# A graph-attention kernel on Trainium2: 13 of the 64 neighbour-sum steps moved into two later passes, 43 instead of 21 query tiles formed on TensorE, and an offset table loaded 32 entries at a time

## The chip, the cores and the metric

The kernel runs on one core of a Trainium2 chip (trn2), as one program with one launch. The metric is the device time of that core in microseconds (us). The inputs are fixed: 2048 nodes with 512 features, a 2048 x 2048 adjacency matrix, 10000 edge pairs, 8 heads of 64.

## The reference, cut to what matters

```python
# layer 0: dense graph attention and an MLP, then residual and layer norm
att = softmax(where(adj > 0, leaky_relu(e_src + e_dst), NEG))      # [8, 2048, 2048]
h = elu(att @ Wh)
x = layernorm(x + mlp(h))                                           # called x1 below
# layer 1: attention over 10000 given pairs, cut down to the pairs in adj
sub, obj = rel_pair_index[:, 0], rel_pair_index[:, 1]
q = (x[sub] @ Wq.T + bq).reshape(-1, 8, 64)
k = (x[obj] @ Wk.T + bk).reshape(-1, 8, 64)
att = ((q * k).sum(-1) / sqrt(64)).T
scores = zeros(8, n, n).at[:, sub, obj].set(att)                    # -inf off adj, 1e-7 on the diagonal
x = layernorm(x + (softmax(scores, axis=2).sum(axis=0) / 8) @ x)
```

In layer 1 nearly all scores are zero. A row of the result is therefore a common coefficient times the plain sum of the node's neighbours (adj @ x1), plus a correction for each of the 10000 edges, plus the diagonal.

## The kernel before, in words

The change lies in layer 1, in the last 440 us of the program. There x1 and its projections q and k lie in DRAM (`x1_dram`, `q_dram`, `k_dram`), and the edges are sorted by the node tile (128 nodes) of their subject, in `ST` = 94 edge tiles of up to 128 edges, in chunks of `CH` = 8 (`CHUNKS` = 12; the last has 6). Each engine follows an order that is written out by hand.

**The gather stage (about 810 to 1051 us).** POOL fetches for each edge tile the k rows (L563) and, for most tiles, the q rows (L568), 128 rows of 2 KB in each indirect DMA. The rows fall into rings of `RING` = 4 buffers (`k_rows`, `q_rows`), and the fetch for tile t waits (`rows_used`) until tile t-4 is used. For the 21 tiles of `Q_TILES` (places `Q_POS` = 3 and 7 of each chunk from the second on) no q rows are gathered. There SP loads the 128 rows of q of one node tile (L487, two buffers `q_node`; it waits for `q_spread`, that is, until the spread two back is done), and TensorE multiplies them by a one-hot matrix (`spread_queries`, L815), which spreads them over the edges into PSUM. This "spread" waits for the one-hot matrix, the node tile and, by `rows_used`, for the tile of two spreads back. DVE multiplies k and q rows (L1436), sums by head (L1438), and once in each chunk, behind tile 4 of it, builds the one-hot matrices of the next chunk (`one_hot`, L1418, 128 x 1024). TensorE transposes these (`one_hot_transposed`, L805), ScalarE copies them out (L1107, L1110), and at a chunk's end `guard_sums` (L786) adds 8 small products of the chunk before.

**The neighbour sums.** In between TensorE computes adj @ x1 in 64 steps (`neighbour_sums`, L769), each of 12 matmuls with 512 columns, in four groups of 16 steps. A group fills banks 0 to 3 of PSUM. The next group starts only when ScalarE has copied these out (`neighbours_kept`, L1116, four copies). Two steps stand ahead of the chunks, `FILL` = (2, 1, 1, 1) puts five into each chunk, and the last two stand ahead of the last `guard_sums`:

```python
for place, units in enumerate(FILL):
    step = sums(units)
    if place == 1 and c + 1 < CHUNKS:
        one_hot_transposed(c + 1)
    elif place % 2 == 0 and spreads:
        spread_queries(spreads.pop(0))
```

**Three passes over the 94 edge tiles** follow on TensorE, of one small matmul for each tile: the limits (L848, softmax shifts by node spread over the edges), the segments (L862, exponentials summed by node), and the coefficients (L875). The column of each matmul depends on the tile's node tile, a number that is read from `k_off` into registers by `node_tiles` (L776), 8 entries in one load. Behind the limits DVE and ScalarE form exponentials in two parts (L1481 to L1490, `p_ready`), for which the segments wait. Behind the segments a chain of DVE operations (L1494 to L1513) forms the coefficients' table.

**The end.** POOL gathers x1 rows (L584) for the edge tiles into a ring of 26 places: from the 15th on (`FREE_SCORES`) these lie where only a finished neighbour sum leaves room (`ax_ps`), and from the 27th on each waits for a final matmul (L887, `fin_ps`). SP reads x1 back into `xs` (L491) behind the last neighbour sum, since `xs` shares its place with the parts of x1 that the sums read. DVE adds the products up (L1558), and the second layer norm ends the program.

Of the kernel before, what the change touches and what calls it, by code (L numbers as in the profile page):

```python
# [51 lines left out]
RING = 4  # L52


def build(nc, a):
    ds = bass.ds
    with ExitStack() as ctx:
# [144 lines left out]
        k_rows = [arena[:, 6144 + 512 * u:6656 + 512 * u] for u in range(RING)]  # L202
        q_rows = [arena[:, 8192 + 512 * u:8704 + 512 * u] for u in range(RING)]
# [30 lines left out]
        ObF = [tab[:, 5488 + 256 * u:5488 + 256 * u + 256].rearrange("p (t e) -> p t e", e=P) for u in range(2)]  # L234
# [103 lines left out]
        k_in = [sem(f"k_in{u}") for u in range(RING)]  # L338
        q_in = [sem(f"q_in{u}") for u in range(RING)]
# [11 lines left out]
        x1_back = sem("x1_back")  # L351
# [15 lines left out]
        FILL = (2, 1, 1, 1)  # L367
        Q_POS = (3, 7)
        Q_TILES = [c * CH + p for c in range(1, CHUNKS) for p in Q_POS if c * CH + p < ST]
        Q_ROWS = [t for t in range(ST) if t not in Q_TILES]  # L370
        WB = 5

# [3 lines left out]
        def _(sp):  # L376
# [114 lines left out]
            sp.wait_ge(ax_ps, 4 * NB)  # L491
            sp.dma_start(xs, x1_dram.rearrange("(t p) n -> p t n", p=P)).then_inc(x1_back, 16)
# [10 lines left out]
        def _(pool):  # L503
# [56 lines left out]
            for t in range(ST):  # L560
                if t >= RING:
                    pool.wait_ge(rows_used, t - RING + 1)
                nc.gpsimd.indirect_dma_start(  # L563
                    out=k_rows[t % RING], out_offset=None, in_=k_dram,
                    in_offset=bass.IndirectOffsetOnAxis(ap=srt[:, t, 1:2], axis=0)).then_inc(k_in[t % RING], 16)
                if t in Q_ROWS:
                    g = Q_ROWS.index(t) % RING
                    nc.gpsimd.indirect_dma_start(  # L568
                        out=q_rows[g], out_offset=None, in_=q_dram,
                        in_offset=bass.IndirectOffsetOnAxis(ap=srt[:, t, 0:1], axis=0)).then_inc(q_in[g], 16)  # L570
# [18 lines left out]
        def _(pe):  # L589
# [171 lines left out]
            def neighbour_sums(step):  # L761
# [4 lines left out]
                for i in range(4):  # L766
# [4 lines left out]
                    if j == NT - 1:  # L771
                        last.then_inc(ax_ps, 1)

            def node_tiles(c):

                _, vals = nc.values_load_multi_w_load_instructions(  # L776
                    k_off[0:1, c * CH:(c + 1) * CH], engines=[mybir.EngineType.PE], min_val=0, max_val=KW * (NT - 1),
                    skip_runtime_bounds_check_because="the table is clamped to the last node tile")
                return vals

            def guard_sums(c):
                pe.wait_ge(sort_step, 4)
                pe.wait_ge(e1_ready, c + 1)
                ks = node_tiles(c)
                for k in range(min(CH, ST - c * CH)):
                    last = mm(ps[:, 4, ds(ks[k], H)], Ob[:, c * CH + k, :], e1b[:, c * CH + k, :], start=False, stop=False,  # L786
# [38 lines left out]
            for c in range(CHUNKS):  # L825
                spreads = [n for n, t in enumerate(Q_TILES) if t // CH == c]
                for place, units in enumerate(FILL):
                    step = sums(units)
                    if place == 1 and c + 1 < CHUNKS:
                        one_hot_transposed(c + 1)  # L830
                    elif place % 2 == 0 and spreads:
                        spread_queries(spreads.pop(0))
                if c:
                    guard_sums(c - 1)
            step = sums(3)
            guard_sums(CHUNKS - 1)
            step = sums(NB * NT)
# [3 lines left out]
            ks_next = node_tiles(0)  # L841
            for c in range(CHUNKS):
                ks = ks_next
                for k in range(min(CH, ST - c * CH)):
                    if k == 3:
                        ks_next = node_tiles((c + 1) % CHUNKS)
                    t = c * CH + k
                    last = mm(ps[:, 6 + t // 64, (t % 64) * H:(t % 64 + 1) * H], ObT[:, t, :], m_b[:, ds(ks[k], H)],  # L848
                              start=(t % 64 == 0), stop=True, skip_group_check=True)
                if c in (7, CHUNKS - 1):  # L850
                    last.then_inc(stat_pe, 1)

# [15 lines left out]
            for c in range(CHUNKS):  # L868
                ks = ks_next
                for k in range(min(CH, ST - c * CH)):  # L870
                    if k == 3 and c < CHUNKS - 1:
                        ks_next = node_tiles(c + 1)
# [738 lines left out]
```

## Time and profile before

| | |
|---|---|
| median of 3 runs | 1250.3 us (1247.65 to 1250.79) |
| the profiled execution's own time | 1248.13 us |
| its span, first to last instruction | 1246.4 us |
| mean granted clock of TensorE | 0.928 of 2.4 GHz |
| TensorE matmul busy | 1085.4 us (87%) |
| DVE busy | 858.1 us (69%) |
| POOL busy | 654.8 us (53%) |
| ScalarE busy | 328.2 us (26%) |
| end of the last neighbour sum | 1051.3 us |
| first matmul of limits, segments, coefficients | 1056.6, 1079.4, 1105.6 us |
| first final matmul | 1126.8 us |

All times are from the start of the span. "idle before" is the time for which an engine did nothing just ahead of an instruction, and the arrow names what ended it; "issue" means that nothing in the profile held it. A clock of 1.00 is 2.4 GHz and one of 0.50 is 1.2 GHz; matmul ends are modelled, so the distance from one start to the next is the time that one takes.

### The profile page before, as it was taken

The numbers are of one execution on the slowest core, as the hardware profiler recorded it, in microseconds if no ns is written. First come the engines' busy times: TensorE is split into PE (matmuls) and PEld (weight loads), VectorE is DVE, ScalarE is ACT, GpSimd is POOL, SyncE is SP. The second block draws the span as 40 slices with busy tenths as digits, with TensorE's granted clock in tenths as the row PEclk, the third lists the DMA queues.
The fourth block names the chain that finished last, engine by engine and source line by source line (L and its number), as shares of the span: only waits on it lengthen the run. The fifth ranks groups of instructions, "written<-read, shape, count | busy, mean of one in ns | idle before, by whom it ended". The sixth has DMA issues, their size and how long they took to land.

```text
span 1246.4 us, 14042 instructions
## 1 busy us (share of the span) xinstructions
PE 1085.4 (87%) x3645; PEld 523.6 (42%) x3665; DVE 858.1 (69%) x1489; ACT 328.2 (26%) x539; POOL 654.8 (53%) x602
## 2 busy tenths in 40 slices
PE   3998599999999999999998999877888887659981
PEld 2565454444444444444443444433434333434420
DVE  4822579999999999999758455576666664157765
ACT  1266730020002101100277333310101112033434
POOL 0022344445888887880057770077777777305770
PEclk9999579999999999999999999988989999558996
DMA  8555401111011011001220232267776777604674
GB/s 253 204 223 219 159 18 27 27 33 26 26 42 27 26 26 34 27 26 34 76 69 10 77 115 102 110 179 218 219 219 210 232 212 217 228 9 143 209 207 150
DMA packets 73376, 145.42 MB, mean 117 GB/s; under 512 B 27527, under 2 KB 28756, under 8 KB 70774
## 3 DMA queue, kind: packets, MB, share of 16 engines
q0 software_dynamic: 31168, 68.85, 19.0%
q1 hardware_dynamic: 34934, 71.66, 16.5%
q10 hardware_dynamic: 7232, 4.40, 1.2%
q8 instruction: 20, 0.33, 0.1%
q14 instruction: 22, 0.18, 0.0%
HBM read 127.52 MB, written 17.33 MB: 116 GB/s over the span
## 4 chain that ended last, share of the span: by engine, by line
PE 76%; DVE 7%; POOL 6%; issue 5%; ACT 4%; DMA 2%; SPq 0%; ACTq 0%; DVEq 0%; POOLq 0%
PE ps L689 35%; PE ps L746 9%; PE ps L887 7%; PE ps L769 6%; PE ps L620 5%; POOL arena L563 3%; POOL arena L568 2%; PE ps L697 2%; PE ps L729 2%; DMA arena<-q_dram,srt 1%; PE ps L862 1%; PE ps L622 1%; PE ps L848 1%; ACT arena L929 1%; PE ps L636 1%
## 5 line engine op out<-in xcount | busy, mean ns | idle before, releaser
L689 PE MATMUL ps<-arena 128*128 128x512 f32 x1024 | 441.4, 594 | 1.6 <-DVE arena L1286 1.6
L1286 DVE SCALAR_TENSOR_TENSOR arena<-arena,q_col,adjT 128x512 f32<-128x512 f32 x512 | 372.5, 749 | 38.7 <-PE ps L689 3.6
L689 PEld LDWEIGHTS ps<-arena 128*128 128x128 f32 x1024 | 195.1, 191 | 247.4 <-issue 159.1
L532 POOL DMA_INDIRECT t_dram<-eid,tidx x80 | 91.6, 1145 | 207.4 <-DMA t_dram<-eid,tidx 145.3
L769 PE MATMUL ps<-U,adjT 128*128 128x512 bf16 x495 | 155.4, 394 | 6.4 <-ACT adjT L1116 5.6
L563 POOL DMA_INDIRECT arena<-k_dram,srt x94 | 97.2, 1034 | 98.4 <-DMA k_dram<-arena 63.5
L548 POOL DMA_INDIRECT s_dram<-pay,addr x80 | 86.1, 1076 | 94.8 <-DVE addr L1340 70.8
L541 POOL DMA_INDIRECT ef<-in_adj,fn_i x80 | 105.6, 1321 | 25.8 <-issue 25.8
L538 POOL DMA_INDIRECT t_got<-t_dram,tidx x80 | 104.0, 1300 | 25.5 <-issue 24.1
L746 PE MATMUL ps<-WT,arena 128*128 128x512 f32 x256 | 114.3, 600 | 3.1 <-ACT arena L1063 3.1
L769 PE MATMUL ps<-arena,adjT 128*128 128x512 bf16 x253 | 99.7, 394 | 0.5 <-issue 0.2
L568 POOL DMA_INDIRECT arena<-q_dram,srt x73 | 77.1, 1056 | 22.3 <-issue 22.3
L1558 DVE TENSOR_TENSOR adjT<-ps,adjT 128x512 f32 x94 | 65.0, 692 | 28.2 <-PE ps L887 16.4
L769 PEld LDWEIGHTS ps<-U,adjT 128*128 128x128 fp8e4 x512 | 50.1, 101 | 71.5 <-issue 18.4
L1436 DVE TENSOR_TENSOR adjT<-arena 128x512 f32<-128x512 f32 x73 | 50.3, 689 | 40.0 <-DMA arena<-q_dram,srt 39.6
L996 ACT ACTIVATE den<-arena 128x512 f32 (+1 forms) x17 | 10.7, 631 | 250.8 <-DVE arena L1266 250.8
L584 POOL DMA_INDIRECT arena<-x_dram,srt x66 | 62.9, 953 | 21.8 <-issue 13.4
L746 PEld LDWEIGHTS ps<-WT,arena 128*128 128x128 f32 x256 | 48.0, 192 | 58.1 <-issue 58.1
L1438 DVE TENSOR_REDUCE WT<-adjT 128x8 f32<-128x512 f32 x94 | 64.5, 686 | 3.2
L887 PE MATMUL ps<-arena,WT 128*128 128x512 f32 x132 | 60.3, 603 | 4.7 <-ACT WT L1152 3.0
L620 PE MATMUL ps<-arena 128*128 128x512 f32 x128 | 60.7, 618 | 1.5 <-ACT arena L904 1.5
L1371 DVE TENSOR_TENSOR arena<-ps,bqk 128x512 f32<-128x512 f32 x32 | 22.1, 692 | 56.5 <-PE ps L746 56.5
(286 smaller groups left out, 1166.0 us busy)
## 6 DMA issues: line engine op xcount, KB each, us to landing
arena<-in_adj SPq DMA_DIRECT2D x16, 1024.0 KB, 5.3
arena<-r_dram SPq DMA_DIRECT2D x32, 256.0 KB, 3.2
arena<-q_dram SPq DMA_DIRECT2D x21, 256.0 KB, 3.8
adjT<-f_dram SPq DMA_DIRECT2D x4, 1280.0 KB, 8.0
arena<-in_x SPq DMA_DIRECT2D x16, 256.0 KB, 3.1
den<-rden_dram ACTq DMA_DIRECT2D x32, 128.0 KB, 2.9
U<-in_x SPq DMA_DIRECT2D x2, 2048.0 KB, 9.6
x_dram<-arena SPq DMA_DIRECT2D x16, 256.0 KB, 2.1
```

The costliest lines, as they stand in the source:

```text
L532: nc.gpsimd.indirect_dma_start(out=t_dram, out_offset=bass.IndirectOffsetOnAxis(ap=tidx[:, t:t + 1], axis=0), in_=eid[:, t:t + 1], in_offs ...
L538: nc.gpsimd.indirect_dma_start(out=t_got[:, t:t + 1], out_offset=None, in_=t_dram, in_offset=bass.IndirectOffsetOnAxis(ap=tidx[:, t:t + 1] ...
L541: nc.gpsimd.indirect_dma_start(out=adj_got[:, t:t + 1], out_offset=None, in_=adj_flat, in_offset=bass.IndirectOffsetOnAxis(ap=fn_i[:, t:t ...
L548: nc.gpsimd.indirect_dma_start(out=s_dram, out_offset=bass.IndirectOffsetOnAxis(ap=addr[:, t:t + 1], axis=0), in_=pay[:, t, :], in_offset= ...
L563: nc.gpsimd.indirect_dma_start(out=k_rows[t % RING], out_offset=None, in_=k_dram, in_offset=bass.IndirectOffsetOnAxis(ap=srt[:, t, 1:2], a ...
L568: nc.gpsimd.indirect_dma_start(out=q_rows[g], out_offset=None, in_=q_dram, in_offset=bass.IndirectOffsetOnAxis(ap=srt[:, t, 0:1], axis=0)) ...
L620: mm(ps[:, 4 + u, :], xT[u][:, k * P:(k + 1) * P], W_in[:, k, :], start=(k == 0), stop=(k == KT - 1))
L689: mm(ps[:, 2 * v + u, :], Us[u][:, j, :], Pw[j % NP_BUF], start=(j == 0), stop=(j == NT - 1)).then_inc(P_free, 1)
L746: last = mm(ps[:, 4 + w, :], x1T[u][:, k * P:(k + 1) * P], wT[k], start=(k == 0), stop=(k == KT - 1))
L769: last = mm(ps[:, i, :], adj8[:, j, (4 * g + i) * P:(4 * g + i + 1) * P], rhs, start=(j == 0 and part == 0), stop=(j == NT - 1 and part == 2))
L887: mm(ps[:, t % 8, :], W[t % WR], x_rows[t % XR], start=True, stop=True).then_inc(fin_ps, 1)
L1286: v.scalar_tensor_tensor(out=Pw[j % NP_BUF], in0=r_b[u], scalar=q_col[:, j, ds(hp * 2 + u, 1)], in1=adjT[:, j, ds(b * BLK, BLK)], op0=ALU.max,
```

## The change

1. `FILL` becomes (1, 1, 1, 1): 48 of the neighbour-sum steps stand in the chunks, two ahead of them and one behind, 51 in all. Six stand in the limits pass, behind chunks 0, 2, 4, 6, 8 and 10 (`FILL_LIMITS`), and seven in the segments pass, behind chunks 0, 1, 3, 4, 6, 7 and 9 (`FILL_SEGMENTS`).
2. `Q_POS` becomes (1, 3, 5, 7): 43 query tiles come from TensorE, 51 from gathers, where it was 21 and 73. SP loads 43 node tiles.
3. The one-hot matrices of the next chunk are built behind tile 3, where it was tile 4, and their transposes now stand right behind the spread for place 3.
4. Five buffers of k rows and three of q rows, where it was four and four. A q gather waits for the gathered tile three back.
5. `node_tiles` loads 32 entries, 3 times for each pass. The next load no longer stands inside a chunk, but ahead of the pass's own first matmul and of its chunks 4 and 8.
6. The read back of x1 into `xs` goes in four quarters, three of them behind `parts_free`, which counts blocks of four steps of the last group.
7. ScalarE copies the last group out behind the exponentials of the limits, not ahead of the logarithm.

```diff
--- before.py
+++ after.py
-RING = 4
+KR, QR = 5, 3
...
-        k_rows = [arena[:, 6144 + 512 * u:6656 + 512 * u] for u in range(RING)]
-        q_rows = [arena[:, 8192 + 512 * u:8704 + 512 * u] for u in range(RING)]
+        k_rows = [arena[:, 6144 + 512 * u:6656 + 512 * u] for u in range(KR)]
+        q_rows = [arena[:, 8704 + 512 * u:9216 + 512 * u] for u in range(QR)]
...
-        FILL = (2, 1, 1, 1)
-        Q_POS = (3, 7)
+        FILL = (1, 1, 1, 1)
+        FILL_LIMITS, FILL_SEGMENTS = (0, 2, 4, 6, 8, 10), (0, 1, 3, 4, 6, 7, 9)
+        Q_POS = (1, 3, 5, 7)
         Q_TILES = [c * CH + p for c in range(1, CHUNKS) for p in Q_POS if c * CH + p < ST]
         Q_ROWS = [t for t in range(ST) if t not in Q_TILES]
         WB = 5
+        LD = 32
...
-            sp.wait_ge(ax_ps, 4 * NB)
-            sp.dma_start(xs, x1_dram.rearrange("(t p) n -> p t n", p=P)).then_inc(x1_back, 16)
+            x1_view = x1_dram.rearrange("(t p) n -> p t n", p=P)
+            for q in range(4):
+                if q < 3:
+                    sp.wait_ge(parts_free, q + 1)
+                else:
+                    sp.wait_ge(ax_ps, 4 * NB)
+                sp.dma_start(xs[:, 4 * q:4 * q + 4, :], x1_view[:, 4 * q:4 * q + 4, :]).then_inc(x1_back, 16)
...
-                if t >= RING:
-                    pool.wait_ge(rows_used, t - RING + 1)
+                if t >= KR:
+                    pool.wait_ge(rows_used, t - KR + 1)
                 nc.gpsimd.indirect_dma_start(
-                    out=k_rows[t % RING], out_offset=None, in_=k_dram,
-                    in_offset=bass.IndirectOffsetOnAxis(ap=srt[:, t, 1:2], axis=0)).then_inc(k_in[t % RING], 16)
+                    out=k_rows[t % KR], out_offset=None, in_=k_dram,
+                    in_offset=bass.IndirectOffsetOnAxis(ap=srt[:, t, 1:2], axis=0)).then_inc(k_in[t % KR], 16)
                 if t in Q_ROWS:
-                    g = Q_ROWS.index(t) % RING
+                    g = Q_ROWS.index(t)
+                    if g >= QR:
+                        pool.wait_ge(rows_used, Q_ROWS[g - QR] + 1)
                     nc.gpsimd.indirect_dma_start(
-                        out=q_rows[g], out_offset=None, in_=q_dram,
-                        in_offset=bass.IndirectOffsetOnAxis(ap=srt[:, t, 0:1], axis=0)).then_inc(q_in[g], 16)
+                        out=q_rows[g % QR], out_offset=None, in_=q_dram,
+                        in_offset=bass.IndirectOffsetOnAxis(ap=srt[:, t, 0:1], axis=0)).then_inc(q_in[g % QR], 16)
...
+                if g == NB - 1 and j % 4 == 3 and j < NT - 1:
+                    last.then_inc(parts_free, 1)
...
-                    k_off[0:1, c * CH:(c + 1) * CH], engines=[mybir.EngineType.PE], min_val=0, max_val=KW * (NT - 1),
+                    k_off[0:1, c * LD:(c + 1) * LD], engines=[mybir.EngineType.PE], min_val=0, max_val=KW * (NT - 1),
...
+            guard_tiles = []
 
             def guard_sums(c):
                 pe.wait_ge(sort_step, 4)
                 pe.wait_ge(e1_ready, c + 1)
-                ks = node_tiles(c)
+                if c % (LD // CH) == 0:
+                    guard_tiles.extend(node_tiles(c // (LD // CH)))
                 for k in range(min(CH, ST - c * CH)):
-                    last = mm(ps[:, 4, ds(ks[k], H)], Ob[:, c * CH + k, :], e1b[:, c * CH + k, :], start=False, stop=False,
+                    last = mm(ps[:, 4, ds(guard_tiles[c * CH + k], H)], Ob[:, c * CH + k, :], e1b[:, c * CH + k, :], start=False, stop=False,
...
                 for place, units in enumerate(FILL):
                     step = sums(units)
+                    if spreads:
+                        spread_queries(spreads.pop(0))
                     if place == 1 and c + 1 < CHUNKS:
                         one_hot_transposed(c + 1)
-                    elif place % 2 == 0 and spreads:
-                        spread_queries(spreads.pop(0))
                 if c:
                     guard_sums(c - 1)
-            step = sums(3)
+            step = sums(1)
             guard_sums(CHUNKS - 1)
-            step = sums(NB * NT)
 
             pe.wait_ge(stat_dve, 2)
             pe.wait_ge(obT_sb, CHUNKS)
-            ks_next = node_tiles(0)
             for c in range(CHUNKS):
-                ks = ks_next
+                if c % (LD // CH) == 0:
+                    ks = node_tiles(c // (LD // CH))
                 for k in range(min(CH, ST - c * CH)):
-                    if k == 3:
-                        ks_next = node_tiles((c + 1) % CHUNKS)
                     t = c * CH + k
-                    last = mm(ps[:, 6 + t // 64, (t % 64) * H:(t % 64 + 1) * H], ObT[:, t, :], m_b[:, ds(ks[k], H)],
+                    last = mm(ps[:, 6 + t // 64, (t % 64) * H:(t % 64 + 1) * H], ObT[:, t, :], m_b[:, ds(ks[t % LD], H)],
                               start=(t % 64 == 0), stop=True, skip_group_check=True)
                 if c in (7, CHUNKS - 1):
                     last.then_inc(stat_pe, 1)
+                if c in FILL_LIMITS:
+                    step = sums(1)
...
                 if c % 8 == 0:
                     pe.wait_ge(p_ready, c // 8 + 1)
-                ks = ks_next
+                if c % (LD // CH) == 0:
+                    ks = node_tiles(c // (LD // CH))
                 for k in range(min(CH, ST - c * CH)):
-                    if k == 3:
-                        ks_next = node_tiles((c + 1) % CHUNKS)
                     t = c * CH + k
-                    last = mm(ps[:, 4, ds(ks[k], 25)], Ob[:, t, :], p25[:, t, :], start=False, stop=False,
+                    last = mm(ps[:, 4, ds(ks[t % LD], 25)], Ob[:, t, :], p25[:, t, :], start=False, stop=False,
                               skip_group_check=True)
+                if c in FILL_SEGMENTS:
+                    step = sums(1)
...
-            if done // NT < NB:
-                neighbours_kept(NB)
...
+            neighbours_kept(NB)
             act.wait_ge(stat_dve, 3)
             act.wait_ge(ax_ev, 4 * NB)
...
-                    if t % CH == 4 and c + 1 < CHUNKS:
+                    if t % CH == 3 and c + 1 < CHUNKS:
```

How instructions stand on TensorE in the middle of a chunk: `L815`/`L829` is the spread, `L805`/`L819` the transposes, `L769`/`L778` the neighbour sums. Before:

```order
L815 MATMUL ps<-arena,WT 128x512 [waits rows_used,node_in0,obF_sb]
L769 MATMUL ps<-U,adjT 128x512 x2
L769 MATMUL ps<-arena,adjT 128x512
...
L805 MATMUL ps<-identb,arena 128x128 [waits obT_sb,ob_ready]
L805 MATMUL ps<-identb,arena 128x128 x7
```

With the change:

```order
L829 MATMUL ps<-arena,WT 128x512 [waits rows_used,node_in1,obF_sb]
L819 MATMUL ps<-identb,arena 128x128 [waits obT_sb,ob_ready]
L819 MATMUL ps<-identb,arena 128x128 x7
L778 MATMUL ps<-U,adjT 128x512 x2
L778 MATMUL ps<-arena,adjT 128x512
...
L829 MATMUL ps<-arena,WT 128x512 [waits rows_used,node_in0,obF_sb]
```

The step that stood between the spread for place 3 and the transposes is gone from there. On POOL, in the middle of the gathers (k rows and q rows), before:

```order
L563 DMA arena<-k_dram,srt 128x512 [waits rows_used]
L568 DMA arena<-q_dram,srt 128x512
L563 DMA arena<-k_dram,srt 128x512 [waits rows_used] x2
L568 DMA arena<-q_dram,srt 128x512
```

With the change:

```order
L570 DMA arena<-k_dram,srt 128x512 [waits rows_used] x2
L577 DMA arena<-q_dram,srt 128x512 [waits rows_used]
```

Twelve gathers stand in a chunk, where it was fourteen, and the q gathers have a wait of their own. At the start of the limits pass on TensorE (`ISA` takes the column from a register), before:

```order
L776 TENSOR_LOAD k_off [waits obT_sb,stat_dve]
L848 ISA
L848 MATMUL ps<-WT,adjT 128x8
...
L776 TENSOR_LOAD k_off
L848 ISA
```

With the change:

```order
L787 TENSOR_LOAD k_off [waits obT_sb,stat_dve]
L859 ISA
L859 MATMUL ps<-WT,adjT 128x8
...
L778 MATMUL ps<-U,adjT 128x512 x2
L778 MATMUL ps<-arena,adjT 128x512
...
L859 ISA
L859 MATMUL ps<-WT,adjT 128x8
```

The second load stood three matmuls into the first chunk. Now the first chunk runs through, a step of neighbour sums follows, and then two chunks.

## Rows read from the trace of the kernel before

**Rows 1.** Busy time by stretch: us, busy (instructions) by engine, PEclk, DMA share, GB/s.

```profile
831.40:1025.20 193.80, 163.92 (x774) 75.17 (x791) 123.38 (x190) 23.32 (x42) 147.12 (x142) 0.94 0.71 217
...
1079.40:1099.30 19.90, 12.86 (x94) 9.75 (x94) 1.20 (x4) 0.00 (x0) 2.85 (x3) 0.50 0.15 42
```

**Rows 2.** Groups of POOL, 831.4 to 1025.2: busy us, mean ns | idle before.

```profile
L563 POOL DMA_INDIRECT arena<-k_dram,srt x80 | 83.0, 1038 | 28.1 <-issue 22.2 <-DVE WT L1438 5.8
L568 POOL DMA_INDIRECT arena<-q_dram,srt x62 | 65.7, 1059 | 18.9 <-issue 18.9
```

**Rows 3.** Timeline of TensorE around one chunk: start us, us, instruction [idle before].

```profile
862.33 0.34 PE L786 MATMUL ps<-WT,arena 128*128 128x8 bf16 x8
862.53 0.59 PE L769 MATMUL ps<-U,adjT 128*128 128x512 bf16 x2
...
867.71 1.02 PE L815 MATMUL ps<-arena,WT 128*128 128x512 f32 x2
868.57 0.59 PE L769 MATMUL ps<-U,adjT 128*128 128x512 bf16 x2
...
872.76 0.62 PE L805 MATMUL ps<-identb,arena 128*128 128x128 bf16 x8 [1.44 <-DVE arena L1418]
873.22 0.59 PE L769 MATMUL ps<-U,adjT 128*128 128x512 bf16 x2
```

**Rows 4.** Timeline of DVE in the same chunk, tiles 3 and 4 of it.

```profile
868.84 0.69 DVE L1436 TENSOR_TENSOR adjT<-arena,ps 128x512 f32<-128x512 f32 x1 [1.57 <-PE ps L815]
...
870.16 0.68 DVE L1436 TENSOR_TENSOR adjT<-arena 128x512 f32<-128x512 f32 x1
...
871.48 1.22 DVE L1418 TENSOR_TENSOR arena<-biota,arena 128x1024 bf16<-128x1024 f32 x1
```

**Rows 5.** Timeline of TensorE: two waits, and what follows each of them.

```profile
939.87 0.38 PE L769 MATMUL ps<-U,adjT 128*128 128x512 bf16 x1 [2.19 <-ACT adjT L1116]
...
946.52 1.02 PE L815 MATMUL ps<-arena,WT 128*128 128x512 f32 x2
...
987.35 0.62 PE L805 MATMUL ps<-identb,arena 128*128 128x128 bf16 x8 [3.37 <-DVE arena L1418]
988.02 0.38 PE L769 MATMUL ps<-U,adjT 128*128 128x512 bf16 x1
...
992.08 1.02 PE L815 MATMUL ps<-arena,WT 128*128 128x512 f32 x2
```

**Rows 6.** One line's instructions, ns min/median/max: the table loads; then SP's node tiles.

```profile
L776 PEldq TENSOR_LOAD <-k_off x48: 587/592/793, 857.3 to 1122.7; - x48
...
DMA to landing us min/median/max: 2.9/3.8/4.6
```

**Rows 7.** Timelines of ScalarE, DVE and TensorE between the last sum and the limits.

```profile
1051.29 2.05 ACT L1116 COPY adjT<-ps 128x512 f32<-128x512 f32 x4 [4.56 <-PE ps L769]
1053.36 1.28 ACT L1135 ACT_TABLE_LOAD   x1
1054.65 0.31 ACT L1135 ACTIVATE WT<-WT 128x128 f32<-128x128 f32 x1
...
1051.42 0.29 DVE L1474 TENSOR_SCALAR WT<-ps 128x128 f32<-128x128 f32 x1 [5.17 <-PE ps L786]
1054.99 0.29 DVE L1476 TENSOR_SCALAR WT<-WT 128x128 f32<-128x128 f32 x1 [3.29 <-ACT WT L1135]
...
1056.63 0.44 PE L848 MATMUL ps<-WT,adjT 128*128 x3 [5.25 <-DVE WT L1478]
```

**Rows 8.** Timelines of TensorE and DVE in and behind the passes.

```profile
1061.08 1.10 PE L848 MATMUL ps<-WT,adjT 128*128 x8 [0.59 <-issue]
...
1076.44 2.05 PE L853 MATMUL ps<-zero 128*128 128x512 f32 x2
...
1109.19 0.61 DVE L1532 TENSOR_TENSOR WT<-ps,WT 128x432 f32<-128x432 f32 x1 [3.00 <-PE ps L875]
...
1126.84 3.78 PE L887 MATMUL ps<-adjT,WT 128*128 128x512 f32 x4 [1.91 <-DVE WT L1536]
```

More of the change, by code:

```diff
@@ L233, in build @@
         v_tmp = tab[:, 6512:6656]
-        ObF = [tab[:, 5488 + 256 * u:5488 + 256 * u + 256].rearrange("p (t e) -> p t e", e=P) for u in range(2)]
+        ObF = [tab[:, 5488 + 512 * u:6000 + 512 * u].rearrange("p (t e) -> p t e", e=P) for u in range(2)]
         g_prod = [tab[:, w:w + 432] for w in (2400, 2832)]
@@ L337, in build @@
         hi_done, r1_ready, mid_done, lo_done = sem("hi_done"), sem("r1_ready"), sem("mid_done"), sem("lo_done")
-        k_in = [sem(f"k_in{u}") for u in range(RING)]
-        q_in = [sem(f"q_in{u}") for u in range(RING)]
+        k_in = [sem(f"k_in{u}") for u in range(KR)]
+        q_in = [sem(f"q_in{u}") for u in range(QR)]
         node_in = [sem(f"node_in{u}") for u in range(2)]
@@ L350, in build @@
         ax_ps, ax_ev = sem("ax_ps"), sem("ax_ev")
-        x1_back = sem("x1_back")
+        x1_back, parts_free = sem("x1_back"), sem("parts_free")
         stat_dve, stat_act, stat_pe = sem("stat_dve"), sem("stat_act"), sem("stat_pe")
@@ L868, in _ @@
             for c in range(CHUNKS):
-                ks = ks_next
+                if c % (LD // CH) == 0:
+                    ks = node_tiles(c // (LD // CH))
                 for k in range(min(CH, ST - c * CH)):
-                    if k == 3 and c < CHUNKS - 1:
-                        ks_next = node_tiles(c + 1)
                     t = c * CH + k
@@ L875, in _ @@
                     last = mm(ps[:, g if g < 4 else g + 2, (t % 16) * KW:(t % 16) * KW + 27], ObT[:, t, :],
-                              T27[:, ds(ks[k], 27)], start=(t % 16 == 0), stop=True, skip_group_check=True)
+                              T27[:, ds(ks[t % LD], 27)], start=(t % 16 == 0), stop=True, skip_group_check=True)
                 if c % 2:
@@ L1107, in one_hot_copied @@
                     nc.scalar.copy(ObF[c % 2][:, 0:n, :],
-                                   psb[:, 6, :].rearrange("p (t e) -> p t e", e=P)[:, Q_POS[0]:CH:Q_POS[-1] - Q_POS[0], :][:, 0:n, :]
+                                   psb[:, 6, :].rearrange("p (t e) -> p t e", e=P)[:, 1:CH:2, :][:, 0:n, :]
                                    ).then_inc(obF_sb, 1)
@@ L1425, in scores @@
                 for t in range(c * CH, done):
-                    u = t % RING
-                    dve.wait_ge(k_in[u], 16 * (t // RING + 1))
+                    u = t % KR
+                    dve.wait_ge(k_in[u], 16 * (t // KR + 1))
                     if t in Q_TILES:
@@ L1433, in scores @@
                         g = Q_ROWS.index(t)
-                        dve.wait_ge(q_in[g % RING], 16 * (g // RING + 1))
-                        q_tile = q_rows[g % RING]
+                        dve.wait_ge(q_in[g % QR], 16 * (g // QR + 1))
+                        q_tile = q_rows[g % QR]
                     v.tensor_tensor(prod[t % 2], k_rows[u], q_tile, ALU.mult).then_inc(prod_ready, 1)
@@ L1520, in residual @@
                 if i == 0:
-                    dve.wait_ge(x1_back, 16)
+                    dve.wait_ge(x1_back, 64)
                 dve.wait_ge(r_scaled, i + 1)
```

## The prediction

> **What bounds the kernel now.** I read the busy times by stretch first, then the groups and timelines of the gather stage, then the stretch between the last neighbour sum and the first final matmul. From the transposes at 831.4 to those at 1025.2, ten chunks take 193.8 us, 19.4 us each [rows 1]. POOL is busy 147.1 us there [rows 1], but each gather also has a gap ahead of it: 83.0 + 65.7 busy and 22.2 + 18.9 of "issue" are 189.8 us for 142 gathers, 1.34 us each, and only 5.8 us are waits [rows 2]. So **POOL sets the pace**: 14 gathers x 1.34 = 18.8 us for a chunk. TensorE would do with less. A neighbour step takes 2.59 us (862.53 to 867.71 are two), a spread 0.86, eight transposes 0.46, a chunk's guard products 0.20 [rows 3]. That is 5 x 2.59 + 2 x 0.86 + 0.66 = 15.3 us a chunk, and the rest is waiting for the one-hot matrices (1.44 us in this chunk, 3.37 in another) or for ScalarE [rows 3, 5]. The two passes behind hardly use TensorE: 94 matmuls of 8 or 25 columns each, in 19.8 us (1056.63 to 1076.44) [rows 7, 8] and 19.9 us at a clock of 0.50 [rows 1], because eight take 1.1 us and a table load adds 0.59 [rows 8].
>
> **The gather stage after the change.** The bounds by engine first. POOL: 12 gathers x 1.34 = 16.0 us a chunk. TensorE: 4 x 2.59 + 4 x 0.86 + 0.66 = 14.5 us. DVE is busy 123.4 / 10 = 12.3 us [rows 1]. None of these is the bound; a **loop through two engines** is. The spread for place 3 releases DVE for tile 3; DVE multiplies, reduces and then builds the next one-hot matrices; and the transposes now stand directly behind that spread. DVE starts 0.27 us behind the spread's end at 868.57, tile 3 takes until 870.16 (1.32), and from the start of one_hot (871.48) to the transposes (872.76) pass 1.28 [rows 3, 4]. Sum: 2.87 us in which TensorE has nothing ahead of it. Before, a step (2.59) and the fourth tile's 1.32 lay in between, hence 1.44 of waiting. So a chunk takes 14.46 + 2.87 = **17.3 us**. ScalarE's copies of a finished group (2.05 us) [rows 7], for which TensorE waited 2.19 us at 939.87 [rows 5], now run beside that wait, in all but the last chunk.
>
> What a wait of 2.87 us does to the clock is the unknown. Behind 3.37 us the next step took 988.02 to 992.08 = 4.06 us, 1.47 more than at full clock; behind 2.19 us two steps took 939.87 to 946.52 = 6.65, again 1.47 more; behind 1.44 us nothing was lost [rows 3, 5]. The bounds are 0 and 1.5 us a chunk. The waits of 2.19 and 3.37 are on both sides of 2.87, and both lost, so I take it for seven chunks of ten: 173.3 + 7 x 1.5 = 183.8 us, **10.0 us less** than 193.8 (5.5 less with all slow, 20.5 with none).
>
> From the last transposes (1025.2) to the end of the last sum (1051.3) are 26.2 us. There will be 7 steps, 5 spreads, transposes and 3 guard products (18.1 + 4.3 + 0.5 + 0.6) and a wait for the copies of the third group (2.05 less a spread, 1.2): 24.7, **1.4 less**. Gather stage: -11.4.
>
> The rings cost nothing in this sum. POOL may run five k tiles ahead, and a tile takes DVE about 2.2 us, so the 3.8 us of landing are covered by some 6. A node tile may be loaded when the spread two back is done, and the next use is two spreads later: at the nearest place 2.59 + 0.20 + 0.86 + 2.59 = 6.2 us, against a landing of 3.8, at most 4.6 [rows 6]. If that cover is gone, it is the third rival. SP has 22 more of these loads, but its queue holds nothing else then, and the same bytes leave POOL's queue.
>
> **Between the last sum and the limits.** Now ScalarE copies the last group (2.05), loads a table (1.28) and only then takes the logarithm, so that DVE goes on at 1054.99, though it had finished its part at 1051.71 [rows 7]. With the copies moved away the table can be loaded early: 1051.71, a logarithm of 0.31, a hop or two of 0.03: 1052.1. **-2.9 us**. The copies' new place, behind the exponentials, hides under the steps of the two passes, and SP's four quarters of x1 land under the 10 us that DVE still needs behind the segments.
>
> **The table load** of 32 entries is in no row. 8 entries take 0.59 us [rows 6]; 32 take between 0.6 and 4 x 0.59 = 2.4. I take 1.2, nearer to the one load that it is than to the four it replaces. Three are exposed, at the head of each pass. The Trainium skill (DMA: Bandwidth & Descriptors, Latency and other measured facts) calls about 600 ns a floor for such a load; by that, 32 entries would take 0.6, and this sum would fall by 1.8 us. Its Runtime: NRT & Kernel Launch (Instruction fetch mechanics) gives some 200 ns for a register loaded from HBM, which speaks against loads of 32; the trace does not agree for this table, since eight took 0.59 us.
>
> **Limits pass.** Before: 1056.63 to 1076.44, 19.8 us. After: the first chunk as now (1.1), six steps (15.5), and 86 small matmuls that can be issued while a step runs. How fast those go is seen at the guard products, which stand behind steps: eight in 0.20 us [rows 3], so 2.2 in all. The start is at 1.2 GHz behind an idle 3 us; taking 1.5 for it [rows 5] and some more for the thinly filled first chunk gives 2.5 for it. The second and third load hide in the lead that the steps give. Sum 21.3, and 0.7 for what isn't quite hidden: 22. With the head's load 0.6 dearer than now: **+2.8**.
>
> **Segments pass.** The wait for the exponentials, from the last small matmul to 1079.4 (some 3 us) [rows 1, 8], stays, and nothing covers it. Its first table load used to be done by then, so +1.2. Then 1.1 + 7 x 2.59 + 2.2 + 2.5 = 23.9, against 1079.4 to 1099.3 = 19.9 [rows 1]: +4.0. Together **+5.2**.
>
> **Coefficients and end.** The head's load (1.2) replaces two inner ones (1.2) ahead of DVE's first product; from there DVE sets the pace (1109.19 to the first final matmul at 1126.84) [rows 8], so 0. POOL can fetch x1 rows 15 to 26 only when the last sum is done, now about 2 us ahead of the end of the segments: 12 x 1.34 = 16 us, while the final matmuls start 27 us behind it. The end's length is as before: 0.
>
> Sum: -11.4 - 2.9 + 2.8 + 5.2 = **-6.3 us** against the profiled execution's 1248.1, so 1241.8; this execution stood 2.2 us under the median of 1250.3, so the forecast is **1244 us**. About 0.3% (3.75 us) is what a measurement of this kernel can tell from no change.
>
> **Rivals.**
> First, as forecast, with three to ten slow chunks and a load of 0.6 to 1.6 us: 1237 to 1250, chance 0.53; 0.39 of it is faster by over 0.3% and 0.14 within.
> Second, a wait of 2.87 us leaves the clock at 2.4 GHz: 10.5 us less, and up to 2 less in the passes, about 1232. For it speaks that the whole chunk is otherwise full; against it the two losses above [rows 5]. Chance 0.16.
> Third, the new spreads come late: a node tile or a gathered row lands in over 6.2 us since the transfers are packed more densely (a share of 0.71 now) [rows 1]. From 2 us more for each chunk the gain of the stage is gone: -1.4 - 2.9 + 8.0 gives 1254, and at 3 us 1264. Against it: longest landing 4.6. Chance 0.15, of it 0.09 slower.
> Fourth, **the other side: the small matmuls of the two passes are not hidden behind the steps**. If TensorE's sequencer takes up each only when the step is over, they keep 1.1 us for eight, 0.135 each against 0.025: 172 x 0.11 = 19 us more, and the four inner loads 5: 1244 + 24 = 1268. It decides from 10 us on, that is, where eight cost more than about 0.65 us. Against it speak the guard products, whose first table load began at 857.3, 5 us ahead of its matmuls at 862.33 [rows 3, 6]: the sequencer was that far ahead. The Trainium skill's page TensorE: Matmul & The Clock Gate (Architectural detail) gives that queue 64 entries; a step and sixteen small matmuls with their weight loads are 56, so it sides with the rows. Chance 0.09.
> Fifth, the load costs by the entry, 2.4 us: 3 x 1.2 more at the heads and some 3 in the passes, 1250. That is what the page on the runtime would lean to. Chance 0.07, within 0.3%.
>
> Faster 0.39 + 0.16 = 0.55; same 0.14 + 0.06 + 0.07 = 0.27; slower 0.09 + 0.09 = 0.18. The range, 1230 to 1258, takes in the first, second and fifth and the near half of the third; the forecast's own is 1237 to 1250.
>
> **What would show it.** Right: chunks of 17.3 or 18.8 us between transposes, each with a wait of about 2.9 us for DVE L1418's successor ahead of them and clock dips behind; POOL with gaps for `rows_used`; the last chunk's end near 1040; the logarithm 0.1 us behind its operand; limits and segments of 22 and 24 us with clocks near 0.9, and table loads of 0.6 to 1.6. Wrong: waits of TensorE for DMA ahead of the spreads, runs of eight small matmuls that still take 1.1 us behind a step, a table load over 2 us, or a final phase longer than 119.6 us from its first matmul.

## The result

The changed kernel takes 1241.9 us (median of 6 runs, 1239.5 to 1244.1) where the kernel before took 1248.3; the ratio is 0.9948 with a 95% interval of 0.9928 to 0.9969. The profiled execution took 1242.9 us, with a span of 1241.2. Against the profiled execution of before that is 5.2 us less, against the median 6.4 less.

The stages of the two traces, in us, with what the prediction gave each:

| stretch | before | after | change | predicted |
|---|---|---|---|---|
| up to the second transposes | 831.4 | 830.9 | -0.5 | 0 |
| ten chunks | 193.8 | 181.3 | -12.5 | -10.0 |
| from there to the last guard products | 26.2 | 25.0 | -1.2 | -1.4 |
| wait ahead of the limits | 5.3 | 3.9 | -1.4 | -2.3 |
| limits | 19.9 | 23.7 | +3.8 | +2.2 |
| wait ahead of the segments | 2.9 | 5.0 | +2.2 | +1.2 |
| segments | 20.0 | 25.0 | +5.0 | +4.0 |
| wait ahead of the coefficients | 6.2 | 8.4 | +2.2 | +1.2 |
| coefficients to the first final matmul | 21.2 | 19.2 | -2.0 | -1.2 |
| final matmuls and end | 119.6 | 118.7 | -0.9 | 0 |

Busy time by stretch of the changed kernel: the ten chunks, the limits, the segments. The columns are those of [rows 1].

```profile
830.90:1012.20 181.30, 151.38 (x709) 69.18 (x709) 122.28 (x191) 23.50 (x38) 129.79 (x125) 0.96 0.77 234
1041.10:1064.90 23.80, 23.28 (x167) 11.94 (x168) 0.69 (x2) 0.63 (x1) 5.65 (x6) 0.86 0.47 147
1069.90:1094.90 25.00, 24.98 (x178) 12.70 (x178) 0.00 (x0) 0.31 (x1) 0.07 (x1) 0.89 0.14 43
```

TensorE's granted clock in the passes is 0.86 to 0.89, where [rows 1] had 0.50 in the segments. In the ten chunks POOL is busy 129.8 us instead of 147.1. Its groups there show that it now waits for tiles to be used (18.0 us, the "DVE WT L1450"), where it had 5.8 us of that [rows 2]:

```profile
L570 POOL DMA_INDIRECT arena<-k_dram,srt x82 | 88.9, 1085 | 37.5 <-issue 19.5 <-DVE WT L1450 18.0
L577 POOL DMA_INDIRECT arena<-q_dram,srt x43 | 42.4, 985 | 14.3 <-issue 14.3
```

What it waits for is the loop that the prediction described. Timeline of DVE (first fence) and TensorE (second) in one chunk, from the spread for place 3 on, to be held against [rows 3, 4]:

```profile
886.60 0.69 DVE L1448 TENSOR_TENSOR adjT<-arena,ps 128x512 f32<-128x512 f32 x1 [0.72 <-PE ps L829]
887.33 0.69 DVE L1450 TENSOR_REDUCE WT<-adjT 128x8 f32<-128x512 f32 x1
887.93 1.22 DVE L1430 TENSOR_TENSOR arena<-biota,arena 128x1024 bf16<-128x1024 f32 x1
```

```profile
885.47 1.02 PE L829 MATMUL ps<-arena,WT 128*128 128x512 f32 x2
889.20 0.62 PE L819 MATMUL ps<-identb,arena 128*128 128x128 bf16 x8 [2.71 <-DVE arena L1430]
889.66 0.59 PE L778 MATMUL ps<-U,adjT 128*128 128x512 bf16 x2
...
892.25 1.02 PE L829 MATMUL ps<-arena,WT 128*128 128x512 f32 x2
```

From the end of the spread (886.33, 2.87 before the transposes) DVE multiplies, reduces and builds, and TensorE has nothing to do. The transposes of the twelve chunks start at 817.69, 830.92, 851.21, 871.88, 889.20, 906.58, 923.90, 942.91, 960.23, 977.55, 994.87 and 1012.19: seven of the ten distances are 17.32 or 17.38 us, one is 19.01, and the first two 20.3 and 20.7.

What the table loads cost now, and how the passes begin; the loads, then TensorE's timeline at the heads of the limits and the segments, at the third load of the limits, and in the coefficients:

```profile
L787 PEldq TENSOR_LOAD <-k_off x12: 2127/2133/2327, 856.4 to 1113.7; - x12
```

```profile
1041.12 1.19 PE L859 MATMUL ps<-WT,adjT 128*128 x8 [3.89 <-issue]
...
1057.40 0.34 PE L859 MATMUL ps<-WT,adjT 128*128 x8
1058.01 1.12 PE L859 MATMUL ps<-WT,adjT 128*128 x8 [0.26 <-issue]
...
1069.89 1.08 PE L874 MATMUL ps<-WT,arena 128*128 128x25 bf16 x8 [4.07 <-DVE WT L1502]
...
1103.27 4.17 PE L888 MATMUL ps<-WT,adjT 128*128 x32 [8.37 <-issue]
1109.55 3.57 PE L888 MATMUL ps<-WT,adjT 128*128 x26 [2.11 <-issue]
```

A load of 32 entries takes 2.13 us, not the 1.2 that the sum took, and at each head it is exposed. Behind a neighbour step eight small matmuls have a span of 0.34 us as shown (0.20 from start to next start, at 1075.60 in the segments), and the eight behind the third load again take 1.1: while a step runs, TensorE's sequencer gets ahead of the matmuls, and the load uses up that lead. The second load does the same at 1050.42, where sixteen take 1.40 us from start to next start and not the 0.40 of the sixteen at 1054.41. In the coefficients each of the two inner loads stands as an idle 2.11 us (the view's window ends inside the second run of 32 matmuls).

ScalarE and DVE between the last guard product and the limits, against [rows 7]: the table load of ScalarE now lies 2 us ahead of the logarithm, which starts as its operand is there, and DVE goes on 0.38 us behind.

```profile
1034.22 1.28 ACT L1146 ACT_TABLE_LOAD   x1
1037.59 0.31 ACT L1146 ACTIVATE WT<-WT 128x128 f32<-128x128 f32 x1 [2.09 <-DVE WT L1486]
...
1037.93 0.33 DVE L1488 TENSOR_SCALAR WT<-WT 128x128 f32<-128x128 f32 x1 [0.38 <-ACT WT L1146]
```

### The profile page after: what moved, and what is told of

Same layout as the page of the kernel before. It is cut to its first block, busy times and chain, and to the rows that moved or that the text cites. A ratio compares the mean times of both kernels' runs of the same rounds, so it can differ in the third digit from the quotient of the medians.

```text
span 1241.2 us, 14183 instructions
## 1 busy us (share of the span) xinstructions
PE 1089.0 (88%) x3709; PEld 520.4 (42%) x3709; DVE 856.4 (69%) x1489; ACT 330.9 (27%) x539; POOL 631.2 (51%) x580
## 3 DMA queue, kind: packets, MB, share of 16 engines
HBM read 127.52 MB, written 17.33 MB: 117 GB/s over the span
## 4 chain that ended last, share of the span: by engine, by line
PE 82%; DVE 8%; ACT 3%; issue 3%; DMA 2%; POOL 1%; SPq 0%; ACTq 0%; DVEq 0%; POOLq 0%
PE ps L698 36%; PE ps L778 12%; PE ps L755 9%; PE ps L900 7%; PE ps L629 5%; PE ps L829 3%; PE ps L706 2%; PE ps L738 2%; DVE arena L1430 1%; PE ps L631 1%; PE ps L645 1%; DVE adjT L1535 1%; ACT arena L942 1%; DVE adjT L1448 1%; POOL arena L570 1%
## 5 line engine op out<-in xcount | busy, mean ns | idle before, releaser
L778 PE MATMUL ps<-U,adjT 128*128 128x512 bf16 x512 | 160.8, 397 | 1.3 <-ACT adjT L1129 1.3
L570 POOL DMA_INDIRECT arena<-k_dram,srt x94 | 101.0, 1075 | 103.5 <-DMA k_dram<-arena 61.6
L778 PE MATMUL ps<-arena,adjT 128*128 128x512 bf16 x256 | 101.0, 394 | 0.0
L778 PEld LDWEIGHTS ps<-U,adjT 128*128 128x128 fp8e4 x512 | 49.4, 101 | 65.3 <-issue 20.5
L1448 DVE TENSOR_TENSOR adjT<-arena,ps 128x512 f32<-128x512 f32 x43 | 29.6, 688 | 54.9 <-PE ps L829 53.6
L1450 DVE TENSOR_REDUCE WT<-adjT 128x8 f32<-128x512 f32 x94 | 64.5, 686 | 3.2
L577 POOL DMA_INDIRECT arena<-q_dram,srt x51 | 50.6, 992 | 20.6 <-issue 16.4
```

The lines of the kernel that those rows point to most:

```text
L570: nc.gpsimd.indirect_dma_start(out=k_rows[t % KR], out_offset=None, in_=k_dram, in_offset=bass.IndirectOffsetOnAxis(ap=srt[:, t, 1:2], axi ...
L778: last = mm(ps[:, i, :], adj8[:, j, (4 * g + i) * P:(4 * g + i + 1) * P], rhs, start=(j == 0 and part == 0), stop=(j == NT - 1 and part == 2))
```

## The experiments

All are edits of the changed kernel. "Ten chunks" is the distance from the second to the twelfth transposes in the run's trace, "middle" that from the end of the last guard products to the first final matmul (75.5 us before, 85.3 with the change). The times are medians of 4 to 12 executions, and each ratio is to executions of the kernel before that were taken beside them. The two stage columns come from one trace each, and there chance has a part: e9 has the changed kernel's middle and e2 its ten chunks, line for line, and their traces show 83.4 against 85.3 and 178.9 against 181.3 us. A stage difference of 2 us is therefore not shown by these columns.

| run | us | ratio to before, 95% interval | ten chunks | middle |
|---|---|---|---|---|
| changed kernel | 1241.9 | 0.9948 [0.9928, 0.9969] | 181.3 | 85.3 |
| e1 transposes later | 1222.5 | 0.9791 [0.9763, 0.9818] | 166.5 | 83.5 |
| e2 loads early | 1234.8 | 0.9902 [0.9882, 0.9922] | 178.9 | 76.7 |
| e3 loads of 8 | 1238.3 | 0.9915 [0.9894, 0.9936] | 184.6 | 79.2 |
| e4 spreads back | 1251.5 | 1.0030 [1.0017, 1.0042] | 191.7 | 85.2 |
| e5 one-hot later | 1268.2 | 1.0152 [1.0130, 1.0174] | 203.4 | 83.8 |
| e6 steps back | 1263.4 | 1.0098 [1.0066, 1.0129] | 211.2 | 70.0 |
| e7 both | 1213.7 | 0.9731 [0.9708, 0.9753] | 166.1 | 73.9 |
| e8 both, free steps | 1214.2 | 0.9719 [0.9698, 0.9741] | 163.8 | 73.0 |
| e9 rings 4, 4 | 1244.2 | 0.9972 [0.9954, 0.9990] | 182.6 | 83.4 |
| e10 both, rings 4, 4 | 1213.3 | 0.9746 [0.9721, 0.9772] | 167.7 | 74.0 |
| e11 both, loads of 8 | 1215.0 | 0.9739 [0.9715, 0.9762] | 165.3 | 75.7 |

**Is it the loop?** e1 puts the transposes behind the third step of the chunk, and ScalarE's copies of a finished group are placed to match.

```diff
                     step = sums(units)
+                    if place == 2 and c + 1 < CHUNKS:
+                        one_hot_transposed(c + 1)
                     if spreads:
                         spread_queries(spreads.pop(0))
-                    if place == 1 and c + 1 < CHUNKS:
-                        one_hot_transposed(c + 1)
```

> The changed kernel, but with the eight transposes behind the third neighbour step of a chunk, where they stood behind the spread for place 3. Theory (the loop spread 3, tile 3, one-hot, transposes sets the chunk's 17.3 us): the step of 2.59 us now covers the wait of 2.87, TensorE needs 14.7 us, and POOL's 12 gathers of 1.34 us become the bound: 16.0 to 16.3 us a chunk, 10 to 13 us less in ten chunks, about 1230 us in all. Rival (POOL or the landing of rows already sets the pace, and the wait for the one-hot matrices only fills the time): 17.3 us a chunk as now, 1242 us.

Measured: 1222.5 us, 19.3 less than with the change and more than expected, and ten chunks in 166.5 us, 16.7 each. Between the two profiled executions the difference is 16.3 us of span, 14.8 of it in the ten chunks; the remaining 3 us of the 19.3 is the distance of these executions from their medians. Busy time and POOL's groups in them:

```profile
833.70:1000.30 166.60, 150.52 (x695) 68.86 (x710) 123.66 (x191) 23.50 (x38) 128.80 (x125) 0.96 0.80 256
```

```profile
L570 POOL DMA_INDIRECT arena<-k_dram,srt x82 | 82.3, 1003 | 25.0 <-issue 23.8 <-DVE WT L1450 1.2
L577 POOL DMA_INDIRECT arena<-q_dram,srt x43 | 48.0, 1117 | 13.1 <-issue 11.6 <-DVE WT L1450 1.5
```

POOL's waits for used tiles fall from 18.0 to 2.7 us, so that it is the bound again, at 1.33 us for each gather. The rival, which had the rows late in any case, is refuted, and the loop's price is confirmed: a step of TensorE could have hidden it.

**The loop the other way.** e5 lets DVE build the one-hot matrices behind tile 4, as before the change.

```diff
-                    if t % CH == 3 and c + 1 < CHUNKS:
+                    if t % CH == 4 and c + 1 < CHUNKS:
```

> The changed kernel, but DVE builds the next one-hot matrices behind tile 4 of a chunk, as before the change, while the transposes stay directly behind the spread for place 3. Theory (the wait of 2.71 us that the profile shows ahead of the transposes is the loop through DVE): it grows by tile 4's 1.32 us to 4.0 and the chunk to 18.6 us, 13 us more in ten chunks, 1255 us; and since the step behind a wait of 3.31 to 3.37 us lost 1.5 us of clock in one trace and nothing in the other, this run also tells how often a wait of 4 us does: with 1.5 to 2.5 us in each chunk the sum is 1270 us, with none 1255. Rival (the transposes wait for something else, so that DVE's order is free): 17.3 us a chunk, 1242 us.

Measured: the wait is 4.02 or 4.03 us in eight chunks, and they take 19.9 to 20.3 us. 14.46 of TensorE's work and 4.18 from the end of the spread to the transposes are 18.6, as expected, and the rest is clock: behind each of these eight waits the transposes and the next step together took 1.55 to 1.69 us more than 0.46 + 2.59. Timeline of TensorE there:

```profile
997.22 0.62 PE L819 MATMUL ps<-identb,arena 128*128 128x128 bf16 x8 [4.03 <-DVE arena L1430]
...
998.68 1.06 PE L778 MATMUL ps<-U,adjT 128*128 128x512 bf16 x2
```

Two matmuls in 0.85 us (the next starts at 999.53) are the rate of 1.2 GHz. In the trace of the changed kernel the same is seen once, behind 923.90, among eight waits of 2.71 us:

```profile
923.90 0.62 PE L819 MATMUL ps<-identb,arena 128*128 128x128 bf16 x8 [2.71 <-DVE arena L1430]
924.36 0.59 PE L778 MATMUL ps<-U,adjT 128*128 128x512 bf16 x2
...
926.20 1.06 PE L778 MATMUL ps<-U,adjT 128*128 128x512 bf16 x2
```

In the other traces it came behind 2 of 9 such waits (e2), 3 of 8 (e3), 4 of 10 (e6) and 1 of 8 (e9). Shorter waits are not safe either: in e11 it came behind a wait of 2.52 us and behind one of 1.96 ahead of the transposes at 980.94, where the granted clock was 0.54 over the next 3.66 us and the chunk took 1.68 us longer; e1 had waits of 1.99 and 2.00 us at the same place, of which the first lost nothing. What tells the ones from the others the runs don't show.

**One part alone.** e4 takes back the spreads and leaves the steps where the change put them; e6 does the opposite.

```diff
-KR, QR = 5, 3
+KR, QR = 4, 4
...
-        Q_POS = (1, 3, 5, 7)
+        Q_POS = (3, 7)
...
-                    if spreads:
+                    if place in (1, 3) and spreads:
```

> The changed kernel with the query tiles of before: places 3 and 7 of each chunk (21 tiles) are spread on TensorE, 73 gathered, four buffers each, everything else as changed. Theory (POOL's gathers bound the stage before at 18.8 us a chunk, so the moved neighbour steps bring nothing there by themselves, and cost their time in the passes): chunks of 18.8 to 19.0 us, 15 us more in ten chunks, near 1257 us, slower than the kernel before. Rival (TensorE's own work bounded the stage before, so the five-to-four steps are the gain and the spreads cost): chunks under 17.3 us, 1242 us or less.

```diff
-        FILL = (1, 1, 1, 1)
-        FILL_LIMITS, FILL_SEGMENTS = (0, 2, 4, 6, 8, 10), (0, 1, 3, 4, 6, 7, 9)
+        FILL = (2, 1, 1, 1)
+        FILL_LIMITS, FILL_SEGMENTS = (), ()
...
-            step = sums(1)
+            step = sums(2)
```

> The changed kernel with the 13 neighbour steps put back (five in each chunk, two behind, none in the passes), all else as changed: 43 spreads. Theory (a chunk is the sum of TensorE's work and the wait for DVE): 17.32 + 2.59 = 19.9 us a chunk, 199 us for ten chunks against 193.8 before the change and 181.3 with it; the passes shrink to about 17 us each, so that 19 us are lost in all, 1261 us, slower than the kernel before: the spreads alone cost, and only both parts together gain. Rival (fewer gathers on POOL are the gain, the steps don't matter): ten chunks under 185 us and 1235 us in all.

e4 took 1251.5 us: slower than the kernel before, by 0.3% (0.2 to 0.4), though less than expected. Its ten chunks need 191.7 us, 19.2 each, which is POOL's 14 gathers (1.35 us each here); that is 10.4 more than with the change, where 15 were expected. Against the kernel before, the moved steps save 2.1 us there, and the middle, with the steps and the loads of 32 in it, is 9.7 longer. e6 took 1263.4 us, 1.0% more than before. Its undisturbed chunks are 19.91 us, the expected 17.32 + 2.59; the ten took 211.2 and not 199, since three waits of 2.7 inside them, and one of 2.15 for ScalarE's copies, were followed by the lower clock, and the waits for these copies came back (1.29, 1.10 and 2.15 us). Its middle took 70.0 us, against 85.3 with the steps: the 13 steps, 33.7 us of work, lengthened the middle by 15.3 and shortened the ten chunks by 29.9. So **neither part gains alone**: fewer gathers help only when TensorE has less to do in a chunk, and fewer steps help only when POOL has fewer gathers.

**The table loads.** e2 issues the first load of each pass ahead of its wait (shown for one of three); e3 loads 8 entries at each chunk.

```diff
+            ks = node_tiles(0)
             pe.wait_ge(stat_dve, 2)
             pe.wait_ge(obT_sb, CHUNKS)
             for c in range(CHUNKS):
-                if c % (LD // CH) == 0:
+                if c and c % (LD // CH) == 0:
```

> The changed kernel, but the first table load of each of the three passes is issued ahead of the wait on which the pass begins. Theory (a load of 32 takes 2.13 us, and at the three heads nothing hides it): each pass begins 2.1 us earlier behind its wait, 6 us less in all, near 1236 us. Rival (the load runs beside the wait's own delay, and TensorE's clock decides): under 2 us less.

```diff
-        LD = 32
+        LD = 8
```

> The changed kernel with 8 entries in a table load, one at the head of each chunk. Theory (a load costs 0.08 us and 0.064 for each entry, 2.13 for 32 and 0.59 for 8): the three heads become 1.5 us shorter each, the inner loads of 0.59 hide in the lead that the neighbour steps give or cost about as much as the two of 2.13 did: 4 to 7 us less, near 1237 us. Rival (a load costs mostly by the piece, so that fewer loads are the gain of the change): 5 us or more slower.

e2: 7.1 us less, the middle 8.6 less. The limits begin 1.71 us behind the last guard product, where it was 3.90, and the segments 2.85 us behind the limits, as before the change. TensorE at the first of these:

```profile
1038.41 1.18 PE L860 MATMUL ps<-WT,adjT 128*128 x8 [1.70 <-DVE WT L1493]
```

Of the 8.6 us, 6.6 are the three waits at the heads; the rest is in the limits, where less clock was lost, and within what one trace can't tell. e3: 3.6 us less, which its interval and that of the changed kernel barely tell from nothing, with 6.1 less in the middle; its ten chunks were 3.3 longer, with more of the waits followed by the lower clock. A load of 32 costs 2.13 us against 0.59 for 8, which, worked out from these two sizes, is 0.064 for each entry and 0.08 for the load. So where the first load of a pass is exposed, 32 entries cost 1.5 us more than 8; whether 32 or 8 is better once it is hidden, e11 asks.

**A kernel from both edits.** e7 is e1 and e2 together.

> The transposes behind the third step and the first table loads ahead of the waits, together. Theory (they lie in different stages, 19 and 7 us): they add, 1215 to 1217 us. Rival (the end phase or the gathers of x1 rows set the end once the passes come earlier): above 1219 us.

1213.7 us: the gains of 19.3 and 7.1 add up, with 1.8 to spare, which is within what the medians can tell. It is 2.7% faster than the kernel before and 2.3% faster than the changed one, from one place of eight transposes and three of table loads. e8 also moves three steps from the passes to the first two chunks.

```diff
-        FILL = (1, 1, 1, 1)
-        FILL_LIMITS, FILL_SEGMENTS = (0, 2, 4, 6, 8, 10), (0, 1, 3, 4, 6, 7, 9)
+        FILL_OF = lambda c: (2, 2, 1, 1) if c == 0 else (2, 1, 1, 1) if c == 1 else (1, 1, 1, 1)
+        FILL_LIMITS, FILL_SEGMENTS = (0, 2, 5, 7, 10), (0, 2, 4, 6, 9)
```

> As the run with both, and three neighbour steps are moved from the passes (one from the limits, two from the segments) to where TensorE still waits at the first two transposes inside the chunks (5.1 us each): two to the first chunk, one to the second. Theory (the waits there are for POOL and DVE, so a step costs nothing): the gather stage keeps its length, the limits get up to 2.6 and the segments up to 5.2 us shorter, less what the small matmuls and inner loads then lose of their cover: 3 to 7 us less, about 1211 us. Rival (the passes are bound by the issue of small matmuls and loads, 12.7 + 4.3 us and the steps' own): under 1 us.

1214.2 us, and the intervals of e7 and e8 overlap: no difference that these runs can tell. Three steps are 7.8 us of TensorE's work, and the middle became 0.9 us shorter. The limits took 21.9 us with five steps and 21.1 with six (e7), the segments 21.2 with five and 22.8 with seven. The clock has a part in this: it was 0.92 in both passes, where e7 had 1.00, and two steps behind long runs of small matmuls (1034.58 and 1057.97) took 3.85 and 4.28 us and not 2.59. That is 3 of the 6.9 us that failed to come. The other 4 fit the rival, by which the passes with fewer steps to run beside are bound by the issue of the small matmuls and the loads; one trace doesn't show more.

**What the rings do.** e9 and e10 take four buffers of each kind, in the changed kernel and in e7; e11 is e7 with loads of 8.

```diff
-KR, QR = 5, 3
+KR, QR = 4, 4
```

> The changed kernel with four buffers of k rows and four of q rows, as before the change (the new split is five and three). Theory (the loop through DVE sets 17.3 us a chunk and the rows land in time either way): 1242 us, ten chunks within 2 us of 181.3. Rival (the fifth k buffer lets POOL run ahead, and is a part of the gain): ten chunks over 184 us and 1245 us or more.

> As the run with both edits (1213.7 us, ten chunks in 166.1), with four buffers of each kind. There the chunk of 16.6 us is near POOL's own 16.1, so the rings can matter. Theory (a k gather may start one tile later, and POOL loses what it can't make up): ten chunks 168 to 176 us, 1216 to 1224 us. Rival (the landing is covered with four as well): within 2 us of 1213.7.

> As the run with both edits, with table loads of 8 entries in place of 32, the first of each pass still ahead of its wait. Theory (0.064 us for each entry and 0.08 for each load: the 9 loads of 32 in the three passes behind the gathers take 19.2 us, 36 loads of 8 take 21.3, and the heads are hidden either way): within 3 us of 1213.7. Rival (many short loads hide better between matmuls than a long one): 3 us or more less than 1213.7.

e9: 1244.2 us, ten chunks 182.6. The intervals of 0.9972 and 0.9948 overlap; the medians' difference of 3 us has an uncertainty of about 3 either way, so a gain of the new rings of up to some 6 us is neither shown nor excluded. e10: 1213.3 us with ten chunks 1.6 us longer; the expected 168 to 176 was too much, and the landing is covered with four as well. e11: 1215.0 us, which its interval does not tell from e7. The middle was 1.8 longer, near the 2.1 that the price by the entry has, but in this trace the step at the head of the limits lost 1.4 us of clock besides (behind a wait of 1.70), so the price is not confirmed by it. With the first load hidden, no difference between loads of 32 and of 8 is shown.

No run takes back ScalarE's later copies or the read back of x1 in quarters; what is said of the first rests on the timelines, and of the second no run tells whether it matters.

## Why the prediction was right, step by step

- **The change as a whole: right.** -6.3 us was the sum; the medians say -6.4, the two profiled executions -5.2. The forecast of 1244 lies 2.1 above the measured 1241.9 only since it started from a median of 1250.3, where that of the comparison is 1248.3.
- **Pace of the gather stage: right.** 17.33 us was worked out for a chunk from rows of before, and 17.32 is what seven chunks show (one of them 17.38). e1 and e5 moved the wait as the loop says, in both directions.
- **The clock: mis-sized.** The step "I take it for seven chunks of ten" put 10.5 us into ten chunks. The trace shows 1.7 us behind one of eight waits of 2.71, and 2.7 each behind the two longer waits of the first chunks (7.44 and 4.94), 7.0 in all. The sum left out three things at the start of the ten chunks: waits of 4.94 and 3.31 us ahead of the transposes at 851.21 and 871.88, 2.8 more than two of 2.71, and, 1.9 less, two spreads and the guard products that the first of the ten distances doesn't have. 173.2 + 7.0 + 2.8 - 1.9 is the 181.1 of the trace within 0.2. The second rival, the clock kept, is nearer to this trace than the forecast's own seven; in other traces up to four of ten lost. One of eight in this trace and not three or four is chance, as far as the runs show.
- **The load of 32: mis-sized**, and this is the step that missed most. 1.2 was taken and 2.13 measured, so of the load the fifth rival (2.4, a price by the entry) was right. The three heads cost 0.9 to 1.0 each more, and the step "the second and third load hide in the lead" failed: eight small matmuls behind each of them took 1.1 us or more again, with limits 1.6 and segments 1.0 over their sums. The middle came out at +9.8 and not +5.2 - 2.9 + 2.8 = +5.1.
- The Trainium skill (DMA: Bandwidth & Descriptors, Latency and other measured facts) calls about 600 ns a floor; the trace agrees for 8 entries (0.59) and shows that it is no price for 32. The Trainium skill (Runtime: NRT & Kernel Launch, Instruction fetch mechanics) gives about 200 ns for each register; the traces agree with a cost for each register, with 64 ns for a table in SBUF in place of its 200.
- **ScalarE's copies: right.** DVE's operand came 2.9 us earlier, counted from the last guard products, and without the load the limits begin 1.71 us behind the last guard product, 3.5 earlier than before (e2).
- **Hiding of small matmuls behind steps: right**, against the fourth rival: eight in 0.2 us up to the next start, except behind the inner loads, and clocks of 0.86 and 0.89.
- **The third rival, spreads that come late, did not happen**: no wait of TensorE for a node tile is in the trace, and e1 runs denser still.
- **The total was right in part because misses cancelled**, of the sum of -6.3 the ten chunks came out 2.5 us better than forecast, the stretches outside chunks and middle 1.2 better, and the middle 4.7 worse. e4 and e6 show that the gain itself hangs on both parts at once.

## What to carry to other kernels

When two engines hand work back and forth once in a chunk, add up the loop and not only each engine's work: here no engine was busy for more than 84% of a chunk of 17.3 us, and letting one independent step of 2.6 us stand in the loop's wait was worth 1.6% of the kernel. A change that relieves one of two nearly equal bounds should be tried together with one that relieves the other, since each alone can lose. And a load of a table into registers took longer the more entries it had, here 2.13 us for 32: issue it ahead of the wait on which its users depend.

## What the runs showed of the hardware

- A table load into TensorE's registers from SBUF took 0.59 us for 8 entries and 2.13 us for 32; from these two sizes, 0.064 us for each entry more.
- Behind waits of TensorE of 4.02 or 4.03 us the transposes and the following step ran at 1.2 GHz for a part each time (8 of 8 in e5, 1.55 to 1.69 us lost); behind waits of 2.7 us in 11 of 43 over five traces (the changed kernel, e2, e3, e6, e9), 1.3 to 1.7 us lost each. It also came behind waits of 2.52, 1.96 and 1.70 us in e11, while a wait of 3.31 in the changed kernel lost nothing.
- ScalarE's load of its function table did not wait for the operand of the instruction that needed it: it ran from 1034.22 to 1035.50, and the operand was ready at 1037.56.
